# Row maxima from one-head products in two row halves instead of block products of two heads

### What is the reference?

```python
Qh = (Q @ W_q).reshape(b, lq, H, DK)          # Q = x: (16, 512, 512), H = 8, DK = 16
Kh = (K @ W_k).reshape(b, lk, H, DK)          # K = V = ctx: (16, 120, 512)
Vh = (V @ W_v).reshape(b, lk, H, DV)
scores = jnp.einsum('bqhd,bkhd->bhqk', Qh, Kh) * scale
attn = jax.nn.softmax(scores, axis=-1)
ctx = jnp.einsum('bhqk,bkhd->bqhd', attn, Vh).reshape(b, lq, H * DV)
X = Q + ctx @ W_o
h = jax.nn.relu(X @ w1.T + b1)
x = h @ w2.T + b2 + X
# second attention
scores = jnp.einsum('brd,bfd->brf', x, ctx_1024)
context = jnp.einsum('brf,bfd->brd', jax.nn.softmax(scores, axis=-1), ctx_1024)
out = x + context
```

### Which lines change?

In the 15 steps with a late part, `rank` now forms one head at a time: 48 rows, 120 columns, on `k_score`, the same keys that the scores use. For each tile of 128 queries eight products alternate between rows 0-47 (bank `early[2 * (t % 2)]`) and rows 64-111 (the next bank). `k_rank`, its two loads per step, their semaphore and the memset that cleared it are removed. The maxima go over the tiles in the new order, four heads of one bank at a time. The prologue keeps its own form (`rank_first`).

```diff
-                for i in range(2):
-                    sp.dma_start(k_rank[SECOND * i:SECOND * i + ROWS, i, :, :].bitcast(fp32), rows[:, SLOTS * i:SLOTS * (i + 1), :]).then_inc(k_rank_loaded, 16)
                 for i in range(2):
                     sp.dma_start(k_score[SECOND * i:SECOND * i + ROWS, :, :].bitcast(fp32), rows[:, SLOTS * i:SLOTS * (i + 1), :]).then_inc(k_score_loaded, 16)
...
                 if not has_late:
-                    pool.wait_ge(score_mm, HEADS)
-                    nc.gpsimd.memset(k_rank.bitcast(fp32), 0.0).then_inc(rows_set, 1)
                     sum_w2()
...
                 def maxima(i):
-                    t, half = i % TILES, i // TILES
+                    t, half = (i // 2, i % 2) if has_late else (i % TILES, i // TILES)
                     dve.wait_ge(rank_mm, HEADS * a + i + 1)
-                    if has_late:
-                        scores = early[i % 4][:, 0:HALF * KEYS].rearrange("q (s i k) -> q s i k", i=2, k=KEYS)
-                        by_slot = neg_max[:, t, :].rearrange("q (i s) -> q s i", i=2)[:, 2 * half:2 * half + 2, :]
-                    else:
-                        scores = early[i % 4][:, 0:HALF * KEYS].rearrange("q (h k) -> q h k", k=KEYS)
-                        by_slot = neg_max[:, t, HALF * half:HALF * (half + 1)]
-                    nc.vector.reduce_max(by_slot, scores, AX.X, negate=True).then_inc(max_done, 1)
+                    scores = early[i % 4][:, 0:HALF * KEYS].rearrange("q (h k) -> q h k", k=KEYS)
+                    by_head = neg_max[:, t, HALF * half:HALF * (half + 1)]
+                    nc.vector.reduce_max(by_head, scores, AX.X, negate=True).then_inc(max_done, 1)
...
-                        if has_late:
-                            last = nc.tensor.matmul(scores, q_stack[0:RANK_ROWS, slot, tile], k_rank[:, :, slot, :], start=True, stop=True)
...
+                def rank(t):
+
+                    if t == 0:
+                        pe.wait_ge(k_score_loaded, 32 * a)
+                        pe.wait_ge(q_rows_loaded, 32 * a)
+                    if t < 2 and first:
+                        pe.wait_ge(x1_done, 2 * t + 2)
+                    elif t == 1:
+                        pe.wait_ge(x1_done, CHUNKS * b + 2)
+                    if t >= 2:
+                        pe.wait_ge(max_done, HEADS * a + 2 * t - 2)
+                    for slot in range(SLOTS):
+                        for i in range(2):
+                            rows = slice(SECOND * i, SECOND * i + ROWS)
+                            last = nc.tensor.matmul(early[2 * (t % 2) + i][:, slot * KEYS:(slot + 1) * KEYS], q_stack[rows, slot, t * PART:(t + 1) * PART],
+                                                    k_score[rows, slot, :], start=True, stop=True)
+                            if slot == SLOTS - 1:
+                                last.then_inc(rank_mm, 1)
...
                 if has_early:
-                    for i in range(4):
-                        rank(i)
+                    rank(0)
+                    rank(1)
                 up(0)
                 if has_early:
-                    for i in range(4, HEADS):
-                        rank(i)
+                    rank(2)
+                    rank(3)
                 up(1)
```

More of the change, by code:

```diff
@@ L29 @@
 SECOND = 64
-RANK_ROWS = SECOND + ROWS
 HEAD_ORDER = [0, 4, 2, 6, 1, 5, 3, 7]
@@ L119, in cross_attention_ffn_attention @@
         k_parts = k_score[0:STACK, :, :]
-        k_rank = k_stack[0:RANK_ROWS, :, :].rearrange("r (i s) k -> r i s k", i=2)
         q_hi, q_lo = wo[:, :].bitcast(fp32r), wq[:, :, :].rearrange("p c r -> p (c r)").bitcast(fp32r)
@@ L219, in cross_attention_ffn_attention @@
         group_v_kept = [sem(f"group_v_kept{g}") for g in range(len(GROUPS))]
-        k_rank_loaded = sem("k_rank_loaded")
         k_score_loaded = sem("k_score_loaded")
@@ L354, in load_k @@
                 if first_rows:
-                    sp.wait_ge(rows_set, 2)
+                    sp.wait_ge(rows_set, 1)
                 else:
@@ L1174, in step, with rank_first @@
                 a = b + 1
-                def rank(i):
+                def rank_first(i):
                     t, half = i % TILES, i // TILES
-                    if has_late:
[L1180 to L1192, removed]
+                    if i == 0:
+                        pe.wait_ge(k_built, 2)
+                    if t == 0:
+                        pe.wait_ge(q_stacked, half + 1)
+                        pe.wait_ge(q_split, 2 * half + 2)
@@ L1193, in rank @@
                     if i >= 4:
-                        pe.wait_ge(max_done, HEADS * a + i - 3)
+                        pe.wait_ge(max_done, i - 3)
                     for n in range(2):
                         slot, scores = 2 * half + n, early[i % 4][:, 2 * KEYS * n:2 * KEYS * (n + 1)]
-                        tile = slice(t * PART, (t + 1) * PART)
-                        if has_late:
-                            last = nc.tensor.matmul(scores, q_stack[0:RANK_ROWS, slot, tile], k_rank[:, :, slot, :], start=True, stop=True)
-                        else:
-                            last = nc.tensor.matmul(scores, q_stack[0:STACK, slot, tile], k_stack[0:STACK, 2 * slot:2 * slot + 2, :], start=True, stop=True)
@@ L1202, in rank @@
-                    last.then_inc(rank_mm, 1)
+                        last = nc.tensor.matmul(scores, q_stack[0:STACK, slot, t * PART:(t + 1) * PART],
+                                                k_stack[0:STACK, 2 * slot:2 * slot + 2, :], start=True, stop=True)
+                    last.then_inc(rank_mm, 1)
+                def rank(t):
+                    if t == 0:
+                        pe.wait_ge(k_score_loaded, 32 * a)
[13 more added lines that the diff above has]
+                                last.then_inc(rank_mm, 1)
@@ L1360, in step @@
                     for i in range(4):
-                        rank(i)
+                        rank_first(i)
                     project_group_v(0)
                     for i in range(4, HEADS):
-                        rank(i)
+                        rank_first(i)
                     project_group_k(1, range(0, 2))
```

### Where does the old version spend its time?

The page is one execution under the profiler, slowest core; times in us unless marked ns, Lnnn a source line. Parts: engine busy times, 40 slices in busy tenths (PEclk is TensorE's granted clock), DMA queues, the critical chain, the costliest instruction groups (busy, mean ns, idle before and its releaser), DMA issues.

```text
span 698.6 us, 12615 instructions
## 1 busy us (share of the span) xinstructions
PE 671.9 (96%) x4236; PEld 561.9 (80%) x4236; DVE 486.1 (70%) x745; ACT 405.6 (58%) x827; POOL 321.6 (46%) x254
## 2 busy tenths in 40 slices
PE   5999899999999999999999999999999999999987
PEld 5887596978879797988879697887969797786876
DVE  5584675759587676959587676958667685866654
ACT  4746728374673847566473838467384845637351
POOL 3739534634543453554444363454345354422430
PEclk9999999999999999999999999999999999999999
DMA  9796252427244252626245242725425262521011
GB/s 319 255 249 196 75 134 78 117 76 193 75 151 116 86 129 84 162 75 182 84 134 133 76 117 78 189 75 162 105 89 127 91 154 76 172 38 62 15 60 61
DMA packets 43216, 84.71 MB, mean 121 GB/s; under 512 B 11345, under 2 KB 23073, under 8 KB 39577
## 3 DMA queue, kind: packets, MB, share of 16 engines
q1 hardware_dynamic: 42761, 83.64, 40.9%
q10 hardware_dynamic: 432, 0.77, 0.3%
HBM read 50.96 MB, written 33.18 MB: 120 GB/s over the span
## 4 chain that ended last, share of the span: by engine, by line
PE 77%; DMA 8%; ACT 7%; issue 2%; SPq 2%; DVE 1%; POOL 1%; ACTq 0%; POOLq 0%
PE early L1307 12%; PE late L1307 10%; PE evens L1321 8%; PE late L1106 8%; PE late L1108 7%; PE late L1107 7%; DMA xT<-xT_dram 7%; PE early L1106 4%; PE early L1107 3%; PE early L1108 3%; PE evens L1248 2%; ACT x1T L697 2%; PE early L1199 2%; PE odds L1248 2%; PE early L1226 2%
## 5 line engine op out<-in xcount | busy, mean ns | idle before, releaser
L522 POOL TENSOR_TENSOR xT_lo<-xT,xT_hi 128x512 fp32r<-128x512 f32 x60 | 82.5, 1407 | 82.8 <-ACT xT_hi L692 82.8
L576 POOL TENSOR_TENSOR x1T_lo<-x1T,x1T_hi 128x512 fp32r<-128x512 f32 x64 | 79.6, 1274 | 85.2 <-ACT x1T_hi L749 85.2
L1106 PE MATMUL late<-x1T_hi,w1T_hi 128*128 128x512 f32 x256 | 102.2, 399 | 2.7 <-ACT hT L662 2.7
L1107 PE MATMUL late<-x1T_lo,w1T_hi 128*128 128x512 f32 x256 | 100.3, 392 | 0.0
L1108 PE MATMUL late<-x1T_hi,w1T_lo 128*128 128x512 f32 x256 | 100.1, 391 | 0.0
L533 POOL TENSOR_TENSOR hT_lo<-inv_sum,hT_hi 128x512 fp32r<-128x512 f32 x16 | 20.7, 1296 | 157.7 <-ACT hT_hi L676 157.7
L893 DVE TENSOR_REDUCE neg_max<-early 128x4 f32<-128x480 f32 x128 | 75.1, 650 | 8.7 <-PE early L1199 6.9
L749 ACT CAST x1T_hi<-x1T 128x512 fp32r<-128x512 f32 x64 | 39.3, 620 | 65.5 <-DVE x1T L1012 63.6
L1307 PE MATMUL early<-hT_hi,w_hi 128*128 128x256 f32 x256 | 72.8, 284 | 1.6 <-POOL hT_lo L533 1.6
L1307 PE MATMUL early<-hT_lo,w_hi 128*128 128x256 f32 x256 | 72.4, 283 | 0.0
L1307 PE MATMUL early<-hT_hi,w_lo 128*128 128x256 f32 x256 | 72.4, 283 | 0.0
(11 more groups left out here) (211 smaller groups left out, 1711.4 us busy)
## 6 DMA issues: line engine op xcount, KB each, us to landing
outT_dram<-x2T SPq DMA_DIRECT2D x64, 256.0 KB, 2.1
xT<-xT_dram SPq DMA_DIRECT2D x15, 1024.0 KB, 5.5
q_stack<-q_kept SPq DMA_DIRECT2D x30, 384.0 KB, 5.7
q_kept<-wo SPq DMA_DIRECT2D x30, 256.0 KB, 2.3
late_keysT<-ctxT_dram SPq DMA_DIRECT2D x17, 240.0 KB, 2.5
q_kept<-wq SPq DMA_DIRECT2D x15, 256.0 KB, 2.4
keys<-ctx_dram SPq DMA_DIRECT2D x16, 240.0 KB, 6.4
k_stack<-k_kept SPq DMA_DIRECT2D x30, 90.0 KB, 2.5
```

Of the source, the lines that this page charges most:

```text
L522: nc.gpsimd.tensor_tensor(xT_lo[:, c, :], xT[p][:, c, :], xT_hi[:, c, :].bitcast(fp32), SUB).then_inc(x_split, 1)
L576: nc.gpsimd.tensor_tensor(x1T_lo[:, c, :], x1T[:, c, :], x1T_hi[:, c, :].bitcast(fp32), SUB).then_inc(x1_split, 1)
L1106: nc.tensor.matmul(out, w_hi, m_hi, start=first and n == 0, stop=False)
L1107: nc.tensor.matmul(out, w_hi, m_lo, start=False, stop=False)
```

### How fast was the old version?

| | |
|---|---|
| median of 3 runs | 698.35 us (698.28 to 701.01) |
| the profiled execution's own time | 700.38 us |
| its span | 698.6 us |
| TensorE (PE) | 671.9 us busy, 96% |
| weight loads (PEld) | 561.9 us busy, 80% |
| VectorE (DVE) | 486.1 us busy, 70% |
| ScalarE (ACT) | 405.6 us busy, 58% |
| GpSimd (POOL) | 321.6 us busy, 46% |
| granted TensorE clock | 0.998 of full speed |

### Did it help?

Change in run time: +0.67%.

The changed kernel takes 703.91 us (median; 702.96 to 705.2), the kernel before 698.33 us in the same comparison: ratio 1.0067, 95% interval 1.004 to 1.0095, 5.6 us slower. The profiled execution of the changed kernel took 705.2 us, its span is 703.3 us.

What follows compares the result with a forecast made beforehand. The prediction took TensorE, busy for 96% of the span, as the bound; 0.8 us less from the products, perhaps taken back by twice as many instructions, summed to about zero: 699 us, range 686 to 713.

Steps and rivals of the forecast that it cites:

- Pairs of products: In TensorE's rank products of each of 15 steps: 16 pairs, each advancing about every 110 ns, bound by weight loads.
- the estimate of 0.86: Weight loads on TensorE: time grows by an estimated 0.86 ns per column, or 110 ns for 128 columns.
- 1.76 us of products a step: Rank products on TensorE: 16 x 0.11 = 1.76 us a step against 1.81, or 0.8 us less in all.
- the sum, "about zero": Whole kernel: 0.8 us less from the products, which twice as many instructions may take back; net change about zero.
- Twice as many instructions: Rank products on TensorE: 32 instructions in the place of 16 in the same time may take the 0.8 us back.
- Off the chain: k_stack loads, memset and order of maxima cost the chain nothing; VectorE's maxima start perhaps 0.2 us later, with slack.
- The strongest case against: Rank products on TensorE: loads or instruction issue run one after the other, 3.5 us a step, 26 us more, 724 us.
- The opposite rival: Rank products on TensorE: loads hide wholly and columns set the pace, 13.6 us less, 685 us.

### Why was the prediction right on the products and missed the loss?

The main cause of the 5.6 us (698.33 to 703.91) is what TensorE pays for going from full contraction (products over 112 or 128 rows) to products in row halves (48 rows) and back: about 0.3 us for each group of products in row halves, two groups in each of 15 steps, 8.7 us in all, of which shorter waits gave some 3 back. Two runs show it. With the changed kernel's same products divided into four groups the kernel took 713.6 us and a step free of waits grew by 0.39 us for each added group; and one product of 48 rows, put into each group of the kernel before, made that kernel 9.4 us slower, 0.44 us a group, of which its own load explains 0.11. The timeline of the weight loads shows it at both edges. Ahead of the second group of a step 0.35 us pass without a load, where before loads followed at 0.04 us:

```profile
425.90 0.97 PEld L1195 LDWEIGHTS early<-k_score,q_stack 48*128 48x128 f32 x16 [0.35 <-issue]
```

Ahead of the first group 0.11 us pass, where before the loads overlapped; and behind each group the first full product takes 0.43 us on the chain of waits, 0.24 before. By the starts of the products about 0.13 us of the second group's loss lie on the way in and 0.18 on the way out.

The Trainium skill's page TensorEngine Tiling (Array Packing), Key Properties, says that changing the tiling mode drains TensorE. The trace agrees, with these 0.35 us without a load and the 0.43 us behind a group.

Point by point:

- *Pairs of products, 0.11 us a pair, bound by the weight loads.* Right. The loads of a group advance 0.111 us a pair. With half the columns in each product a group still took 1.01 us of 1.03; with 96 weight columns in the place of 128 it took 0.82, which is 0.82 ns a column against the estimate of 0.86. The Trainium skill's page TensorE: Matmul & The Clock Gate, LDWEIGHTS, gives the load's time as its number of columns over 1.2, in ns, whatever the contraction; an estimate by that rule is 107 ns for 128 columns and 80 for 96. The trace agrees within 5 ns, at 111 and about 85 from pair to pair; the row of a single load of 128 columns shows 0.19 us, so the rule fits the pace and not that duration.
- *So 1.76 us of products a step in the place of 1.81, 0.8 us less in all.* The pairs alone came near it: 16 x 0.111 = 1.78, half a us less in all. The step that failed is the sum, "about zero", which had no term for the edges of a group: 0.32 us more a group on the chain of waits (1.03 in the place of 0.90, and 0.43 in the place of 0.24 behind it), 0.58 us a step after a small gain in the layer's spacing, 8.7 us in 15 steps. A row that the prediction quoted had a sign of it: the first weight loads of the scores, also products in row halves (49 rows), stand in the kernel before with "[0.35 <-issue]" beside them. I read their 0.28 us and passed over the idle time ahead of them.
- *Twice as many instructions may take the gain back.* Not seen: twice the loads advanced in the same time, a pair in 0.111 us where one full product took 0.113.
- *Off the chain: the removed loads, the memset, the maxima.* Right as far as tested. With the two loads and the memset put back the kernel took 703.85 us, no more and no less. VectorE's idle time ahead of the maxima rose from 8.7 to 17.1 us, and its busy time there stayed (75.1 and 75.3 us); no wait of TensorE on it shows.
- *The loss of 8.7 us arrived as 5.6.* The prediction had no such term. ScalarE waits for the load of x ahead of the second relu; that wait fell from 28.5 to 23.3 us and TensorE's wait for relu from 5.8 (3.1 + 2.7) to 2.4 (1.8 + 0.6). That this is slack taken up by a longer step is argued and not shown by itself: with four groups a step the two waits went on to 16.0 and 1.7 us, and with the removed loads put back they did not return (20.6 and 2.2).
- *The strongest case against, loads one after the other, 724 us.* Not met, not even with neighbouring products of the source in the same row half: 705.2 us in a single execution, as the loads still went in pairs.
- *The opposite rival, columns set the pace, 685 us.* Not met: half the columns took 0.02 us off a group.
- *699 us, range 686 to 713, most likely the same time.* The measured 703.91 lies within the range and the loss of 0.67% is small, but it is clear of the noise (interval 1.004 to 1.0095). The pair's pace was foreseen by its mechanism; that the whole came out so near was in part luck, as the sum left out 8.7 us and the waits gave some 3 back, and neither is a term of the sum or of the range.

What stays open: why a group costs 0.39 us when it is added between products of the layer and 0.29 on average in the changed kernel, and where the last 1.3 us of the difference between 11.7 us of longer steps and 9.7 us of kernel time went with four groups.

### To carry to other kernels

Before moving products from full contraction to row halves, count the places where TensorE goes over, not only the products: each excursion cost 0.3 to 0.4 us here, as much as three products of 240 columns. Two row halves at once gained nothing here, as the weight loads set the pace: with 128 weight columns a pair advanced every 0.11 us, even with half its columns, and one full product of 240 columns took no longer. Whether they gain where the columns bind was not tested. Idle time marked "issue" beside the first load of a group of another shape is a sign to look for in the profile before such a change is made. It is no measure of the price: ahead of the two groups of a step it was 0.35 and 0.11 us of idle loads, while the chain of waits lost 0.32 us at either.

### What the hardware did that I had not expected

Products in different row halves went as two streams: with four products of the lower half ahead of four of the upper in the source, the trace has loads starting at 0, 13, 108 and 121 ns, and the group took 1.09 us against 1.03 in alternating order. That TensorE itself reordered them is not shown, as the trace does not give the order in the compiled program.
